# Decoder layer on one core: loops written out, and normalisation statistics taken row block by row block

## The diff under test

Every loop over q, which the engines ran as loops with jumps, is written out for each value of q. In phase three `norm_front` is parted: `statistics` takes the statistics of one row block and is called between the additions. Besides, the lists of TensorE, ScalarE and VectorE in phase three have several items in another place; each item still occurs once. The opening of phase three, ahead of the first period, is reordered in the same way (not shown).

```diff
@@ periods of phase one, two and three, and the q loops of phase two @@
-            with eng.Fori(0, Q - 1) as q:
+            for q in range(0, Q - 1):
...
-            with eng.Fori(1, Q - 1) as q:
+            for q in range(1, Q - 1):
...
-            with sp.Fori(0, Q) as q:
+            for q in range(0, Q):
...
-            with pe.Fori(0, Q) as q:
+            for q in range(0, Q):
...
-            with eng.Fori(0, Q - 1) as q:
+            for q in range(0, Q - 1):
@@ -1602,41 +1602,41 @@
                 turn_probabilities(2)
                 if more:
                     scores(q, b + 1, 0)
+                ffn_taken.place(pe, q, b, 4)
+                attend(0)
                 pr_ready[0].item(pe, q, b, T)
                 pt_taken.item(pe, q, b, 1)
                 turn_probabilities(3)
-                ffn_taken.place(pe, q, b, 4)
-                attend(0)
+                attend(1)
+                attend(2)
+                pt_taken.item(pe, q, b, 3)
                 pt_taken.item(pe, q, b, 2)
                 turn_probabilities(4)
-                attend(1)
-                pt_taken.item(pe, q, b, 3)
-                attend(2)
                 turn_probabilities(5)
                 pr_ready[1].item(pe, q, b, T)
                 pt_taken.item(pe, q, b, 4)
                 turn_probabilities(6)
                 if more:
                     scores(q, b + 1, 1)
+                pt_taken.item(pe, q, b, 5)
+                turn_probabilities(7)
                 o_taken.item(pe, q, b, 1)
                 attend(3)
-                pt_taken.item(pe, q, b, 5)
-                turn_probabilities(7)
+                attend(4)
                 pt_taken.item(pe, q, b, 6)
-                attend(4)
+                attend(5)
                 turn_probabilities(8)
-                if more:
-                    scores(q, b + 1, 2)
-                attend(5)
                 pr_ready[1].item(pe, q, b, T)
                 pt_taken.item(pe, q, b, 7)
                 turn_probabilities(9)
-                if more:
-                    scores(q, b + 1, 3)
                 pt_taken.item(pe, q, b, 8)
                 turn_probabilities(10)
+                if more:
+                    scores(q, b + 1, 2)
                 o_taken.item(pe, q, b, 2)
                 attend(6)
+                if more:
+                    scores(q, b + 1, 3)
                 attend(7)
                 pt_taken.item(pe, q, b, 9)
                 attend(8)
...
@@ -1812,48 +1812,49 @@
                 high_probabilities(q, b, 1)
                 high_probabilities(q, b, 2)
                 high_probabilities(q, b, 3)
+                high_output(q, b, 0)
                 high_probabilities(q, b, 4)
-                high_output(q, b, 0)
                 high_probabilities(q, b, 5)
                 if more:
                     exponential(q, b + 1, 0)
                 high_probabilities(q, b, 6)
                 high_probabilities(q, b, 7)
+                high_output(q, b, 1)
                 if more:
                     exponential(q, b + 1, 1)
-                high_output(q, b, 1)
                 high_probabilities(q, b, 8)
+                high_probabilities(q, b, 9)
                 if more:
                     exponential(q, b + 1, 2)
-                high_probabilities(q, b, 9)
                 high_output(q, b, 2)
                 high_probabilities(q, b, 10)
                 high_probabilities(q, b, 11)
+                high_weights(q, b, 0)
                 if more:
                     exponential(q, b + 1, 3)
                 high_output(q, b, 3)
-                high_weights(q, b, 0)
                 high_weights(q, b, 1)
                 if more:
                     exponential(q, b + 1, 4)
+                    normalize(q, b + 1, 4)
+                    exponential(q, b + 1, 5)
+                    exponential(q, b + 1, 6)
                 high_weights(q, b, 2)
-                if more:
-                    normalize(q, b + 1, 4)
-                high_weights(q, b, 3)
-                if more:
-                    exponential(q, b + 1, 5)
                 if more > 1:
                     high(q, b + 2, 0, xt_ready, xt_hi_ready)
                     high(q, b + 2, 1, xt_ready, xt_hi_ready)
                     high(q, b + 2, 2, xt_ready, xt_hi_ready)
                     high(q, b + 2, 3, xt_ready, xt_hi_ready)
                 if more:
-                    exponential(q, b + 1, 6)
                     exponential(q, b + 1, 7)
                 if more > 1:
                     sc_ready.item(act, q, b + 1, STEPS)
                     high_query(q, b + 2, 0)
                     high_query(q, b + 2, 1)
+                if more:
+                    normalize(q, b + 1, 5)
+                high_weights(q, b, 3)
+                if more > 1:
                     high_query(q, b + 2, 2)
                     high_query(q, b + 2, 3)
                 high(q, b, 0, x3t_ready, x3t_hi_ready)
@@ -1861,7 +1862,6 @@
                 high(q, b, 2, x3t_ready, x3t_hi_ready)
                 high(q, b, 3, x3t_ready, x3t_hi_ready)
                 if more:
-                    normalize(q, b + 1, 5)
                     normalize(q, b + 1, 6)
                     normalize(q, b + 1, 7)
 
...
@@ -1984,11 +1985,13 @@
             for m in range(M):
                 low(0, 1, m, xt_hi_ready, xt_taken)
 
-            def norm_front(q, b, taken, which):
-                for t in range(T):
-                    taken.item(dve, q, b, t + 1)
-                    ins = nc.vector.bn_stats(stats[:, t], x3[:, t])
-                ins.then_inc(step.sem, 1)
+            def statistics(q, b, which, t, added):
+                added.item(dve, q, b, t + 1)
+                ins = nc.vector.bn_stats(stats[:, t], x3[:, t])
+                if t == T - 1:
+                    ins.then_inc(step.sem, 1)
+
+            def norm_front(q, b, which):
                 step.item(dve, q, b, 2 * which + 1)
                 nc.vector.memset(veps[:], LN_EPS)
                 for t in range(T):
...
@@ -2038,66 +2041,68 @@
             def period(q, b, more):
                 if more:
                     largest(q, b + 1, 0)
+                low_probabilities(q, b, 4)
                 low_output(q, b, 0)
-                low_probabilities(q, b, 4)
                 if more:
                     largest(q, b + 1, 1)
                 low_probabilities(q, b, 5)
                 low_probabilities(q, b, 6)
-                if more:
-                    largest(q, b + 1, 2)
                 low_probabilities(q, b, 7)
                 low_output(q, b, 1)
                 if more:
-                    shares(q, b + 1, 0)
+                    largest(q, b + 1, 2)
                 low_probabilities(q, b, 8)
                 if more:
-                    shares(q, b + 1, 1)
                     largest(q, b + 1, 3)
-                    shares(q, b + 1, 2)
                 low_probabilities(q, b, 9)
                 low_output(q, b, 2)
                 low_probabilities(q, b, 10)
                 low_probabilities(q, b, 11)
+                if more:
+                    shares(q, b + 1, 0)
+                low_weights(q, b, 0)
+                if more:
+                    shares(q, b + 1, 1)
+                    largest(q, b + 1, 4)
                 low_output(q, b, 3)
-                low_weights(q, b, 0)
-                if more:
-                    largest(q, b + 1, 4)
+                if more:
+                    shares(q, b + 1, 2)
+                    normalize(q, b + 1, 0)
+                    normalize(q, b + 1, 1)
+                    shares(q, b + 1, 3)
+                    shares(q, b + 1, 4)
                 low_weights(q, b, 1)
                 if more:
-                    normalize(q, b + 1, 0)
+                    largest(q, b + 1, 5)
+                    largest(q, b + 1, 6)
                 bo_added.item(dve, q, b, 1)
                 add_projected(q, b, 0)
                 if more:
-                    normalize(q, b + 1, 1)
-                    shares(q, b + 1, 3)
-                    normalize(q, b + 1, 2)
-                    shares(q, b + 1, 4)
-                    largest(q, b + 1, 5)
-                    largest(q, b + 1, 6)
+                    shares(q, b + 1, 5)
+                statistics(q, b, 0, 0, proj_taken)
                 add_projected(q, b, 1)
                 add_projected(q, b, 2)
-                if more:
-                    normalize(q, b + 1, 3)
-                low_weights(q, b, 2)
-                low_weights(q, b, 3)
-                if more:
-                    shares(q, b + 1, 5)
+                statistics(q, b, 0, 1, proj_taken)
+                statistics(q, b, 0, 2, proj_taken)
                 add_projected(q, b, 3)
                 if more > 1:
                     low(q, b + 2, 0, xt_hi_ready, xt_taken)
                     low(q, b + 2, 1, xt_hi_ready, xt_taken)
                     low(q, b + 2, 2, xt_hi_ready, xt_taken)
```

(67 more changed lines are left out.)

## The program it belongs to

```python
x = _layernorm(x + rwkv_block(x))                       # phases one and two
q = split_heads(x @ Wq.T + bq)                          # 16 heads of 32 channels
attn = softmax(einsum("bhnd,bhmd->bhnm", q, k))         # 77 keys
o = einsum("bhnm,bhmd->bhnd", attn, v)
x = _layernorm(x + o @ Wo.T + bo)
h1 = einsum("gmh,goh->gmo", x, W1) + b1                 # one pair W1, W2 for each group of rows
h2 = einsum("gmo,gho->gmh", h1, W2) + b2
x = _layernorm(x + h2)
```

## The kernel as it stood

| what | value |
|---|---|
| time, median of 3 | 2206.57 us (2205.67 to 2207.56) |
| profiled execution | 2206.29 us, its span 2204.5 us |
| TensorE (PE) busy | 2025.7 us, 92% |
| VectorE (DVE) busy | 1503.4 us, 68% |
| ScalarE (ACT) busy | 1184.5 us, 54% |
| from 1655 to 2204 us (phase three) | PE 482.6, DVE 374.0, ACT 358.3 us busy |

### One profiled run, no edit

How to read it: one execution, slowest core, us unless ns; L and a number is a source line. 1 busy time by engine, 2 the same in 40 slices (tenths; PEclk the granted TensorE clock), 3 DMA queues, 4 the chain that set the end, 5 groups by cost and what they waited for, 6 DMA issues and landing times. The chain is left out here.

```text
span 2204.5 us, 28077 instructions
## 1 busy us (share of the span) xinstructions
PE 2025.7 (92%) x9072; PEld 1613.7 (73%) x9072; DVE 1503.4 (68%) x2325; ACT 1184.5 (54%) x2617; POOL 140.1 (6%) x73
## 2 busy tenths in 40 slices
PE   5999999989999986999999999999957999999986
PEld 4777777768777765877878778787745777777764
DVE  7989888979889884554545545455434777767775
ACT  7667677767867664322222222222138677676661
POOL 0000000000000000010010100101010011111101
PEclk9999999999999998999999999999977999999998
DMA  4143424243343455332513325142240122120111
GB/s 154 67 163 115 153 96 181 100 168 112 136 153 125 162 201 184 123 104 69 172 48 124 100 72 171 40 133 96 76 157 15 34 63 62 62 61 30 62 32 45
DMA packets 116940, 232.67 MB, mean 106 GB/s; under 512 B 12731, under 2 KB 13499, under 8 KB 113765
## 3 DMA queue, kind: packets, MB, share of 16 engines
q1 hardware_dynamic: 102229, 197.85, 26.5%
q10 hardware_dynamic: 14608, 33.58, 3.9%
HBM read 180.73 MB, written 50.66 MB: 105 GB/s over the span
## 5 line engine op out<-in xcount | busy, mean ns | idle before, releaser
L1144 ACT ACTIVATE b_relu<-b_wide 128x512 f32<-128x512 f32 x128 | 76.5, 598 | 524.5 <-PE b_wide L83 524.5
L1228 DVE TENSOR_TENSOR b_sq<-b_relu 128x512 f32<-128x512 f32 x128 | 88.5, 692 | 250.4 <-ACT b_relu L1144 250.3
L81 PE MATMUL a_joint<-a_wt_hi 128*128 128x512 f32 x512 | 207.8, 406 | 24.7 <-issue 14.9
L81 PE MATMUL b_wide<-b_in_hi,w_hi 128*128 128x512 f32 x512 | 204.4, 399 | 20.6 <-POOL b_in_lo L1173 17.0
L82 PE MATMUL b_wide<-b_in_lo,w_hi 128*128 128x512 f32 x512 | 202.4, 395 | 0.0
L82 PE MATMUL b_back<-b_wv_lo,b_sq_hi 128*128 128x512 f32 x512 | 202.2, 395 | 0.0
L83 PE MATMUL b_back<-b_wv_hi,b_sq_lo 128*128 128x512 f32 x512 | 202.2, 395 | 0.0
L81 PE MATMUL b_back<-b_wv_hi,b_sq_hi 128*128 128x512 f32 x512 | 201.9, 394 | 0.0
L83 PE MATMUL b_wide<-b_in_hi,w_lo 128*128 128x512 f32 x512 | 201.9, 394 | 0.0
L83 PE MATMUL a_joint<-a_wt_hi,a_wt_lo 128*128 128x512 f32 x512 | 201.6, 394 | 0.0
L82 PE MATMUL a_joint<-a_wt_lo,a_wt_hi 128*128 128x512 f32 x512 | 201.3, 393 | 0.0
(11 more groups left out here) (196 smaller groups left out, 4821.3 us busy)
## 6 DMA issues: line engine op xcount, KB each, us to landing
a_wt<-w_dram SPq DMA_DIRECT2D x128, 512.0 KB, 3.2
b_w<-w_dram SPq DMA_DIRECT2D x128, 256.0 KB, 2.8
b_h<-h_scratch SPq DMA_DIRECT2D x9, 1024.0 KB, 5.5
a_x<-x_dram SPq DMA_DIRECT2D x8, 1024.0 KB, 5.2
h_scratch<-a_h ACTq DMA_DIRECT2D x8, 1024.0 KB, 4.5
x_scratch<-a_x ACTq DMA_DIRECT2D x8, 1024.0 KB, 6.2
wc_scratch<-a_k ACTq DMA_DIRECT2D x32, 256.0 KB, 2.0
rc_scratch<-a_going ACTq DMA_DIRECT2D x32, 256.0 KB, 2.0
```

The source lines that it names most:

```text
L81: nc.tensor.matmul(out, s_hi, m_hi, start=start, stop=False)
L1144: nc.scalar.activation(relu[:, o % 2], wide[o % 2][:], ACT.Relu).then_inc(relu_done.sem, 1)
L1228: nc.vector.tensor_tensor(sq[:, o % 2], relu[:, o % 2], relu[:, o % 2], ALU.mult).then_inc(sq_done.sem, 1)
```

## Expected

The prediction took TensorE, busy for 92% of the span, to bound the kernel. Its terms, 18 + 5 + 10 + 2 - 8 = 27 us of gain, led to 2180 us, with a range of 2166 to 2194 us.

## Timing with the edit

The edit saved 1.7% of the run time.

The changed kernel takes 2168.49 us (median; 2167.01 to 2169.09), the kernel before beside it 2206.95 us: a ratio of 0.9825 with a 95% interval of 0.9808 to 0.9842, or 38.5 us less. The prediction was 2180 us, with 2166 to 2194 us as its range.

The account below looks back on a forecast made before the run.

Parts of the forecast that it names:

- TensorE bounds the kernel: Whole kernel: TensorE is busy for 92% of the span, so what counts is what shortens its idle stretches.
- The statistics hold up TensorE at each turn of a period: Phase three: moving three of four statistics between the additions takes 1.8 us off at ten places, 18 us.
- 5 us for the slow matmuls behind the wait: Phase three, behind the stretch: a shorter wait removes part of the slow matmul records, 0.7 us seven times, 5 us.
- Jumps of the loops: Phase one: two waits of 4.12 us, 8 us, plus 2 us for pace; phase two: three jumps, 2 us.
- 8 us held back for the reordering: Phase three: shifted attention products, row maxima and output parts are mostly absorbed; 8 us against the gain for later copies.
- Fetching the written-out instructions could stall: TensorE: fetching stalls it 20 us, with 3 us more wait in eight periods; about 2216 us; chance of slower 0.03.

## Looking back

### Why the time came out as it did, and where the prediction missed

The kernel became 38.5 us faster (2206.95 to 2168.49 us), and two parts of the change did it. With only the loops written out it took 2190.0 us against 2208.53 us, 18.5 us less; with the statistics taken block by block on top, and nothing reordered, 2167.55 us, another 22.5 us less. Everything else in the change, the new order of attention products, row maxima, copies and output parts, won nothing: added alone to written-out loops it gave 2193.08 us, 3.1 us more. The main cause is thus time that TensorE sat idle, with the slow matmuls behind it: waiting for VectorE's statistics in phase three, at each turn of a period and at its end (22.5 us), and for its own instructions at the two places where phase one's loop went back (11.6 us of the loops' 18.5).

- **TensorE bounds the kernel, and idle stretches of TensorE are what counts.** Right. Its matmuls were busy 2025.7 us before and 2019.2 us after, while the span fell by 37.2 us.
- **The statistics hold up TensorE at each turn of a period; 1.8 us for each of ten places, 18 us, and 5 us for the slow matmuls behind the wait.** Right in mechanism; 23 us were counted, 22.5 us measured, and that the sum fits so well is in part luck. The wait went from 2.24 to 0.66 us, so a place gave 1.6 us and ten gave 16 us, not 18. The part for the pace was real, but of no fixed size: a like period of phase three (five in its middle do the same work) is 63.7 us where the clock stays up and 65.3 us where the granted clock falls to 1.2 GHz behind the 2.3 us wait. Of the seven turns three had a fall in the profiled execution of the kernel before (some 4.6 us) and five in that of the kernel with the loops written out (some 8 us). With the statistics block by block, the old order and the wait at about 0.7 us, none of these periods had a fall, and each took 62.1 us.
- **Jumps of the loops: 10 us in phase one, 2 us in phase two.** The mechanism was right and the term too small: 12 us counted, 18.5 us measured, of which the traces put 15.9 in phase one and 1.3 in phase two. The slow matmuls behind a jump were counted as 1 us each. They are twelve behind the first jump, at a record of 0.63 us and not 0.40 us, over 2 us, and some eight behind the second: the two periods that begin with a jump took 105.2 and 103.7 us against 98.7 us, 11.6 us together. The rest of phase one's gain, 4.3 us, was not counted at all. Some 3 us of it come from the periods themselves: one without a jump fell from 98.7 to 98.1 us too. In the loop TensorE sat up to 0.4 us, four times in each stretch of 100 us, and written out once, for 0.26 us; that it works out wait values that depend on q in registers there is the likely reason, and not shown. About 1 us lies ahead of the first joint product, where equal kernels differ by as much.
- **The jump itself.** It is the return to an earlier place, on TensorE, that costs, and the cost goes with the bringing of instructions. Loops of a single turn, with branches but no way back, took 2169.41 us, as good as none. Phase one's loop on TensorE alone gave 2180.63 us, and waits of 4.33 and 4.6 us at its two seams; the loops on all other engines gave 2171.86 us. The DMA queue that brings TensorE's instructions (`q8 instruction`) made a transfer within each such wait, with TensorE's loop alone and in the kernel before. It made none in phase two from 1021 to 1629 us, where TensorE's waits at the three jumps are 0.73 to 0.77 us, and none in phase three from 1801 to 2091 us, where no gap shows at a jump.
- **8 us held back for the reordering.** This is the step that failed. The order costs 3.1 us with the statistics together, and with them parted 2.2 us by the ratios (0.9815 and 0.9825 of 2208.5 us), both within the scatter of the runs. The traces have the loss mostly in the last two periods, which took 3.8 and 2.3 us longer; with the statistics parted, the five like periods together took 311.7 us in the new order and 310.5 us in the old. Held back without a row that showed a loss, the 8 us took the forecast 5 to 6 us too high; with the 6.5 us that the loops' term lacked, that is the distance from 2180 to 2168.5 us.
- **Fetching the written-out instructions could stall.** It did not: that queue made 72 transfers in place of 49, and TensorE's waits without a releaser in phase one's joint products fell from 14.9 us to 2.1 us.

In sum: 18.5 + 22.5 - 2.2 = 38.8 us, against 38.5 us measured.

Each of the two parts was run without the other, so the split is shown and not argued. The Trainium skill, "Runtime: NRT & Kernel Launch", section "Instruction fetch mechanics", says that instructions are fetched ahead in sequence, and that a taken branch to a place outside what is held makes the engine wait for a fetch. The traces agree: there is a transfer in each of the 4.1 us waits of phase one, on the queue named above, and none at the returns in phases two and three, and the loops of a single turn, with nowhere to go back to, cost 0.2 to 0.4 us at a seam. The ways back differ in length: some 1730 matmuls and weight loads (2 x 433 x 2) in phase one, 1536 in phase two, 1232 in phase three. That the length decides what has to be brought again fits, but was not tried on its own, and stays open; so does the share of the wait values in registers, which is read from the periods without a jump and was not run alone.

### What to carry to other kernels

When an engine that bounds the kernel waits for a helper at every turn, look at what the helper does between its last needed input and the thing waited for, and move all of it that could have run earlier into the helper's own waits: here three of four statistics, for 22.5 us. Count the matmuls behind a wait as well as the wait, by their records in the timeline, and for a loop look at the seam on the bounding engine, and at what its instruction queue moves there, before writing it out: phase one's was worth 5 to 6.5 us a jump, phase three's nothing. Don't book a loss or a gain for reordered items without a row that shows a wait which they end.

### What the runs showed of the hardware that was not expected

- A wait of TensorE of about 2.3 us is sometimes followed by a fall of its granted clock and sometimes not, in one and the same execution: four of five like periods in one kernel, two of five in another that did the same in phase three. Each fall made a period 1.6 us longer.
- A loop on TensorE in phase one cost 4.1 us at its seams where the other engines looped too, and 4.3 and 4.6 us where they did not; the others' loops cost 3.1 us in that phase through small delays, not at the seam.
- A loop on TensorE can run without a single transfer of its instruction queue: none in 608 us of phase two (1021 to 1629 us), where the same work written out took 20 transfers. Neither form made TensorE wait for more than 0.8 us there.
- GpSimd's root of the variances, behind the projection, took 1.40 us where VectorE wrote the low part of a weight block beside it (the changed order), and 1.02 us where VectorE took a row maximum (the old order). The rows, with start and duration, from the timeline of GpSimd, of the changed kernel and then of the one with the old order and the statistics parted:

```profile
1963.92 1.40 POOL L1892 TENSOR_TENSOR c_rstd<-c_veps,c_half_neg 128x4 f32<-128x4 f32 x1 [25.40 <-DVE c_veps L2001]
```

```profile
1966.49 1.02 POOL L1892 TENSOR_TENSOR c_rstd<-c_veps,c_half_neg 128x4 f32<-128x4 f32 x1 [24.97 <-DVE c_veps L2000]
```

Neither the same root behind the feed-forward product nor any other work of GpSimd lasted longer for it (1.01 us there in both), and 0.4 us off the bounding engine cost the kernel nothing that could be seen in the like periods. In the last two periods that root lies on TensorE's path, and its waits for the normalised rows were 10.9 us in the changed kernel and 10.0 us in the one with the old order: two times 0.4 us would give that, though nothing parts it from the other moves.
